# Centring of x2 for tiles 0 to 13 on GpSimd instead of VectorE, with new instruction orders

**Trace summary.** How to read it: one execution, slowest core, us unless ns; L and a number is a source line. 1 busy time by engine, 2 the same in 40 slices (tenths; PEclk the granted TensorE clock), 3 DMA queues, 4 the chain that set the end, 5 groups by cost and what they waited for, 6 DMA issues and landing times.

```text
span 257.9 us, 5663 instructions
## 1 busy us (share of the span) xinstructions
PE 249.1 (97%) x1632; PEld 225.6 (87%) x1641; DVE 236.4 (92%) x1016; ACT 213.6 (83%) x322; POOL 148.3 (57%) x231
## 2 busy tenths in 40 slices
PE   8999999999999999999999999999999999899975
PEld 8899999999989988999988988998898879778854
DVE  3765899999999999999999989999999999989995
ACT  2579465864549999999999989999998899799691
POOL 3366272204679537868976799187355589342712
PEclk9999999999999999999999999999999999999999
DMA  6992102000200003040180205003003133033011
GB/s 207 327 330 83 64 3 61 5 0 22 62 8 15 1 3 61 22 85 20 20 146 0 71 14 104 22 3 81 4 12 72 41 84 43 3 94 85 7 41 62
DMA packets 25456, 15.40 MB, mean 60 GB/s; under 512 B 16272, under 2 KB 24464, under 8 KB 25424
## 3 DMA queue, kind: packets, MB, share of 16 engines
q1 hardware_dynamic: 24864, 14.24, 21.0%
q0 software_dynamic: 272, 0.79, 1.3%
q10 hardware_dynamic: 288, 0.00, 0.1%
HBM read 9.77 MB, written 2.10 MB: 46 GB/s over the span
## 4 chain that ended last, share of the span: by engine, by line
PE 57%; DVE 29%; issue 5%; DMA 4%; ACT 2%; SPq 1%; DVEq 1%; ACTq 0%
PE score L265 16%; DVE cand L1777 9%; PE bank L414 7%; PE bank L273 7%; PE bank L265 7%; DVE pT_low L1762 3%; PE bank L409 3%; PE bank L410 3%; PE bank L411 3%; DVE e_all L1810 3%; PE bank L469 3%; DMA wo_T<-in_L_xattn_Wo 3%; PE bank L445 2%; DVE g_max L1998 2%; DVE best L1787 2%
## 5 line engine op out<-in xcount | busy, mean ns | idle before, releaser
L1777 DVE MAX8 cand<-s_sb 128x8 f32<-128x50 f32 (+1 forms) x512 | 65.0, 201 | 5.0 <-ACT s_sb L1255 3.5
L265 PE MATMUL score<-k_high,q_low 128*128 128x400 f32 (+1 forms) x128 | 49.4, 386 | 0.0
L265 PE MATMUL score<-k_high,q_high 128*128 128x400 f32 (+1 forms) x128 | 44.1, 345 | 0.0
L265 PE MATMUL score<-k_low,q_high 128*128 128x400 f32 (+1 forms) x128 | 44.1, 345 | 0.0
L1255 ACT ACTIVATE s_sb<-score 128x400 f32<-128x400 f32 x64 | 31.5, 508 | 12.7 <-PE score L265 7.7
L414 PE MATMUL bank<-vo,pT 128*128 128x257 f32 (+1 forms) x160 | 38.9, 381 | 0.1
L409 PE MATMUL bank<-vo_high,pT_low 128*128 128x258 f32 x128 | 38.2, 298 | 0.0
L1032 POOL TENSOR_TENSOR g<-g,b_bc 128x512 f32<-128x512 f32 x24 | 30.7, 1295 | 11.6 <-ACT g L1336 11.6
L410 PE MATMUL bank<-vo_low,pT_high 128*128 128x258 f32 x128 | 36.2, 283 | 0.0
L411 PE MATMUL bank<-vo_high,pT_high 128*128 128x258 f32 x128 | 36.1, 282 | 0.0
L414 PEld LDWEIGHTS bank<-vo,pT 128*128 128x128 f32 (+1 forms) x160 | 28.6, 190 | 4.1 <-ACT pT L1311 0.8
(11 more groups left out here) (173 smaller groups left out, 627.5 us busy)
## 6 DMA issues: line engine op xcount, KB each, us to landing
x_in<-in_x SPq DMA_DIRECT2D x16, 128.0 KB, 2.5
w_sb<-in_L_ffn_w SPq DMA_DIRECT2D x2, 1024.0 KB, 10.5
x_res<-in_x SPq DMA_DIRECT2D x16, 128.0 KB, 2.3
out<-o_sb SPq DMA_DIRECT2D x16, 128.0 KB, 2.0
ctx_sb<-in_ctx SPq DMA_DIRECT2D x3, 400.0 KB, 7.0
b_bc<-in_L_ffn_b POOLq DMA_DIRECT2D x1, 512.0 KB, 3.8
ctx_sb<-in_ctx SPq DMA_DIRECT2D x1, 401.0 KB, 7.8
w_q<-in_L_xattn_Wq SPq DMA_DIRECT2D x1, 256.0 KB, 3.1
```

The lines of the kernel that those rows point to most:

```text
L265: ins = pe.matmul(out, a, b, start=(i == 0), stop=(i == len(steps) - 1))
L1777: ins = dve.max(cand[:, t % 2, k:CAND:PIECES], s_sb[:, t % 2, k * PIECE:end])
```

**Old kernel.**

| | before |
|---|---|
| median of 3 runs | 260.4 us (260.34 to 261.44) |
| the profiled execution's own time | 260.87 us |
| its span in the profile | 257.9 us |
| PE busy | 249.1 us (97%) |
| PEld busy | 225.6 us (87%) |
| DVE busy | 236.4 us (92%) |
| ACT busy | 213.6 us (83%) |
| POOL busy | 148.3 us (57%) |
| chain that ended last | PE 57%, DVE 29%, issue 5%, DMA 4%, ACT 2% |

**Reference program.**

```python
def _layernorm(x, axis=-1, eps=1e-05):
    m = jnp.mean(x, axis=axis, keepdims=True)
    v = jnp.var(x, axis=axis, keepdims=True)
    return (x - m) / jnp.sqrt(v + eps)
...
def bitlinear(x, w, b):
    xq = act_quant(rmsnorm(x))        # scale: 127 / max(|x|) of the row
    wq = weight_quant(w)              # to -1, 0, 1
    return jnp.einsum('bsd,fd->bsf', xq, wq) + b
...
x = x + _L0_xattn_ref(_layernorm(x, axis=-1), ctx_1024, 32, ...)   # top 32 of 1601 scores, softmax
x = x + _L0_ffn_ref(_layernorm(x, axis=-1), ...)                   # bitlinear, gelu, bitlinear
```

**Patch.** GpSimd gets a function `centre`, and its list calls it for tiles 0 to 13; VectorE's list keeps `centre(14)` and `centre(15)`. The sums and buffers stay the same. GpSimd's version waits, as VectorE's did, for the mean, and from tile 4 on also for `y1_ready`, that is for the quantising of the tile four before in the same buffer; VectorE's has the same wait added. Besides, the lists of all five engines are permuted; no other call is added or dropped.

```diff
@@ gpsimd @@
+            def centre(t):
+
+                u, v, base = t % 2, t % 4, t // 2 * X2S
+                pool.wait_ge(x2_step[u], base + 3)
+                if t >= 4:
+                    pool.wait_ge(y1_ready, t - 3)
+                pool.tensor_scalar(cen[:, v, :], x2[:, v, :], ln2_mv[:, v, 0:1], None, ALU.subtract).then_inc(x2_step[u], 1)
...
+            centre(12)
+            keep_residual(5, 1)
             residual(14)
             scales_2(5)
+            centre(13)
             scales_1(6)
             quantise_1(6, 0)
             quantise_1(6, 1)
...
@@ vector, centre(t) @@
                 dve.wait_ge(x2_step[u], base + 3)
+                dve.wait_ge(y1_ready, t - 3)
                 dve.tensor_scalar(cen[:, v, :], x2[:, v, :], ln2_mv[:, v, 0:1], None, ALU.subtract).then_inc(x2_step[u], 1)
...
@@ vector, the list around tile 13 @@
+            best_8(15, 0)
+            moments(13)
             leave_weights(14, 0)
-            moments(13)
+            mean_and_spread(13)
             output(8)
-            mean_and_spread(13)
-            best_8(15, 0)
-            centre(13)
+            centred_max(12)
             drop_8(15, 0)
+            negate_largest(15)
             centred_max(13)
-            negate_largest(15)
...
@@ tensor, one of its many permuted places @@
-            scores(0, 1)
             project_keys(3, 0)
             project_keys(3, 1)
+            scores(0, 1)
             project_values(0)
+            scores(0, 2)
+            scores(0, 3)
             project_values(1)
-            scores(0, 2)
             weight_mean()
-            scores(0, 3)
```

More of the change, by code:

```diff
@@ L555, in _ @@
             up(1, 0)
+            up(1, 1)
             scores(5, 1)
-            up(1, 1)
+            scores(5, 2)
             turn_weights(3, 2)
-            scores(5, 2)
+            turn_queries(3)
             scores(5, 3)
+            weighted(3, 0)
             turn_weights(3, 3)
-            weighted(3, 0)
-            turn_queries(3)
             weighted(3, 1)
@@ L602, in _ @@
             scores(8, 2)
+            scores(8, 3)
+            turn_weights(6, 2)
             down(1)
-            turn_weights(6, 2)
-            scores(8, 3)
             weighted(6, 0)
+            scores(9, 0)
             turn_weights(6, 3)
@@ L651, in _ @@
             scores(11, 1)
+            down(4)
+            weighted(9, 0)
+            turn_weights(9, 2)
             scores(11, 2)
-            down(4)
-            turn_weights(9, 2)
+            turn_queries(6)
+            turn_weights(9, 3)
             scores(11, 3)
-            turn_queries(6)
-            weighted(9, 0)
-            turn_weights(9, 3)
             weighted(9, 1)
@@ L688, in _ @@
             weighted(11, 0)
+            weighted(11, 1)
+            scores(14, 0)
             turn_weights(11, 2)
-            weighted(11, 1)
+            scores(14, 1)
             turn_weights(11, 3)
-            scores(14, 0)
-            scores(14, 1)
             weighted(11, 2)
+            turn_weights(12, 0)
             weighted(11, 3)
-            turn_weights(12, 0)
             turn_weights(12, 1)
+            down(7)
             scores(14, 2)
+            turn_weights(12, 2)
+            weighted(12, 0)
             scores(14, 3)
-            down(7)
-            weighted(12, 0)
-            turn_weights(12, 2)
+            turn_weights(12, 3)
             weighted(12, 1)
-            turn_weights(12, 3)
             weighted(12, 2)
@@ L833, in _ @@
             turn_counts(5)
+            load_x(5)
             turn_y2(0)
-            load_x(5)
+            load_residual(5)
             turn_counts(6)
-            load_residual(5)
+            store(0)
             turn_y2(1)
             load_residual(6)
-            load_residual(7)
             turn_counts(7)
             turn_y2(2)
-            store(0)
+            load_residual(7)
+            turn_y2(3)
+            load_residual(8)
             load_x(6)
-            load_residual(8)
-            turn_y2(3)
             turn_counts(8)
             load_x(7)
+            store(1)
+            store(2)
+            turn_y2(4)
+            turn_counts(9)
+            store(3)
             load_residual(9)
[L850 to L853, removed]
             turn_y2(5)
             turn_counts(10)
-            store(2)
+            load_residual(10)
+            turn_counts(11)
+            load_residual(11)
+            store(4)
             turn_y2(6)
-            store(3)
-            store(4)
-            turn_counts(11)
             turn_counts(12)
-            load_residual(11)
+            load_residual(12)
+            store(5)
             turn_y2(7)
-            load_residual(12)
+            load_residual(13)
+            store(6)
             turn_counts(13)
-            load_residual(13)
-            store(5)
-            store(6)
+            store(7)
+            load_residual(14)
             turn_y2(8)
-            load_residual(14)
+            turn_y2(9)
             turn_counts(14)
-            turn_y2(9)
+            load_residual(15)
+            turn_y2(10)
+            store(8)
             turn_counts(15)
[L874 to L877, removed]
+            turn_y2(11)
             store(9)
-            turn_y2(11)
             store(10)
@@ L1070, in _ @@
             normalise_scale(2)
+            load_ffn_biases()
             normalise(2, 0)
             split_queries(1)
+            ternary(1)
             normalise(2, 1)
             normalise_scale(3)
+            residual(0)
             residual(1)
-            split_queries(2)
-            residual(2)
             normalise(3, 0)
             normalise(3, 1)
-            ternary(1)
+            split_queries(2)
+            centre(0)
+            centre(1)
+            keep_residual(0, 0)
+            residual(2)
             scales_1(0)
@@ L1086, in _ @@
             add_bias(0, 1)
+            add_bias(1, 0)
+            add_bias(1, 1)
+            centre(2)
+            split_queries(3)
             residual(3)
             normalise_scale(4)
[L1089 to L1092, removed]
             normalise(4, 0)
             scales_2(0)
-            keep_residual(0, 0)
+            centre(3)
             scales_1(1)
+            residual(4)
             quantise_1(1, 0)
@@ L1110, in _ @@
             scales_2(1)
+            normalise(5, 0)
             dequant_2(1)
-            normalise(5, 0)
+            centre(4)
+            centre(5)
+            normalise(5, 1)
             scales_1(2)
@@ L1125, in _ @@
             normalise_scale(6)
+            keep_residual(1, 1)
+            centre(6)
             residual(7)
+            normalise(6, 0)
+            split_queries(5)
+            scales_2(2)
             residual(8)
-            split_queries(5)
-            normalise(6, 0)
-            scales_2(2)
             dequant_2(2)
             normalise(6, 1)
+            centre(7)
+            keep_residual(2, 0)
+            keep_residual(2, 1)
             scales_1(3)
-            keep_residual(2, 0)
             quantise_1(3, 0)
@@ L1137, in _ @@
             dequant_1(3)
-            keep_residual(2, 1)
-            keep_residual(3, 0)
             add_bias(6, 0)
-            residual(9)
             add_bias(6, 1)
-            residual(10)
             add_bias(7, 0)
             add_bias(7, 1)
+            residual(9)
+            normalise_scale(7)
+            centre(8)
+            normalise(7, 0)
+            keep_residual(3, 0)
             split_queries(6)
             scales_2(3)
+            centre(9)
             keep_residual(3, 1)
-            normalise_scale(7)
             scales_1(4)
+            normalise(7, 1)
             quantise_1(4, 0)
-            normalise(7, 0)
             quantise_1(4, 1)
             dequant_1(4)
+            residual(10)
             dequant_2(3)
-            normalise(7, 1)
             add_bias(8, 0)
@@ L1159, in _ @@
             add_bias(9, 0)
+            centre(10)
             add_bias(9, 1)
@@ L1163, in _ @@
             residual(11)
+            centre(11)
             keep_residual(4, 0)
@@ L1419, in _ @@
             take_keys(1, 1)
+            round_context(3)
             take_keys(2, 0)
             take_keys(2, 1)
+            copy_scores(0, 0)
+            take_keys(3, 0)
             sum_weights(0)
-            copy_scores(0, 0)
+            take_keys(3, 1)
+            copy_scores(0, 1)
             sum_weights(1)
-            take_keys(3, 0)
-            copy_scores(0, 1)
+            copy_scores(0, 2)
             take_values(0)
-            take_keys(3, 1)
-            copy_scores(0, 2)
+            take_values(1)
             copy_scores(0, 3)
-            take_values(1)
             copy_scores(1, 0)
@@ L1469, in _ @@
             take_weights(2, 3)
+            exp_all(3)
+            take_y1(0)
             copy_scores(4, 2)
-            take_y1(0)
+            hidden(0, 0)
             copy_scores(4, 3)
```

(263 more changed lines are left out.)

312 lines of the change are left out of this document (143 added, 169 removed).

**Estimate beforehand.** TensorE was taken to pace the middle and a chain through VectorE the end. Gains of 1.5 and 1.1 us, less 0.4 us for crossings, gave 260.4 - 2.2 = 258.2 us, range 255.3 to 261.7 us.

**After the run.** The edit cost 0.85% of the run time.

The kernel became slower: 262.94 us in the median of 16 runs (262.51 to 264.07), against 260.59 us for the kernel before, measured again beside it (259.78 to 262.92, 16 runs). The ratio is 1.0085, with a 95% interval of 1.0066 to 1.0103. The profiled execution took 262.95 us; its span is 260.9 us against 257.9 us.

What follows compares the result with a forecast made beforehand.

Steps and rivals of the forecast that it cites:

- 14 operations of about 0.50 us, by its quantising of the same shape: On GpSimd: the 14 moved centrings were to take about 0.50 us each, 7.0 us in all.
- GpSimd has time to spare: From 160 to 180 us: GpSimd has 7.65 us free, while TensorE and VectorE are busy for 19.86 and 19.35 us.
- 0.4 us for the added crossings of engines: Between mean and maximum: one more crossing of engines per moved centring, 0.4 us taken off the 2.6 us gain.
- The relief of VectorE by 8.6 us: On VectorE: 14 centrings removed at the mean of 0.615 us, 8.6 us of its time, little of which shows.
- The gain of 1.5 us from TensorE's hidden waits: First products of score chunks, 386 ns against 345: 1.5 us won of 5.3 us that look like hidden waits.
- The 1.1 us from the late centring on the chain: End of the kernel: a VectorE centring of 1.13 us at 210.64 us stands in the chain; about 1.1 us won.
- The strongest way to the other side: GpSimd's in-order list delays quantising; TensorE waits 0.5 us in each of seven pairs: 262.8 us; slower by over 0.5%: 0.21.

**Why the prediction was wrong.**

The prediction was 258.2 us, with a range of 255.3 to 261.7 us; measured were 262.94 us, outside the range and on the other side of the kernel before, which took 260.59 us beside it.

**The main cause is the operation that GpSimd was given.** A subtraction of a per-row value from a tile of 128 x 256 takes it 0.937 us, and the same centring as a multiplication and an addition takes 0.482 us; in GpSimd's timeline around 140 us, the next operation began 0.91 us after the one and 0.45 us after the other. With only that form changed, and all lists kept, the time fell from 262.94 to 259.76 us, where it can't be told from the kernel before (ratio 0.9993, 0.9958 to 1.0028). In a kernel with the same 14 centrings moved, but the calls otherwise in the order of before, the same edit took the time from 264.46 to 258.46 us. This is shown by runs.

**The step that failed** is "14 operations of about 0.50 us, by its quantising of the same shape". The shape was the same and the operation was not: quantising multiplies and adds, centring subtracts. The 14 operations came to 13.1 us of GpSimd's time instead of 7.0 us. No row of the trace before had a subtraction of that kind on GpSimd, and the prediction should have said that 0.50 us was a guess from a different operation.

**That GpSimd has time to spare** (7.65 us free in 20 us) was right, and was not what counted. What counts is when things come out of its in-order list. TensorE's weight loads waited for GpSimd's quantised tile and for the low part of the queries for 1.0 us (0.8 + 0.2) before and for 3.0 us (2.4 + 0.6) after, and VectorE's maximum then waits 1.7 us for the centring itself. With the multiplying form in the same lists these waits are 1.1 us and 0.3 us, so the long operation makes most of them; the sum had 0.4 us for the added crossings of engines. Part of it is where the operations fall: two normalisings on GpSimd took 2.19 and 2.23 us beside VectorE's masking instead of 0.55 us, and none did so with the multiplying form. This is not needed for a loss: with the subtracting form in the old order of calls no normalising took over 0.57 us, and the time was 264.46 us.

**The relief of VectorE by 8.6 us** was too large: its busy time fell from 236.4 to 231.2 us, by 5.2 us. Its centrings went from 9.8 us to 0.7 us, the two that it keeps, but other groups grew, the masking of the weights from 30.1 to 30.8 us, the count's comparison from 7.6 to 8.2 us, and several by 0.1 to 0.4 us.

**The gain of 1.5 us from TensorE's hidden waits** before score products was expected from VectorE's relief, and that did not bring it. The first products became 9 ns shorter, 1.2 us over 128, but they are as short (376 ns) with the new lists and all centrings on VectorE, and stay long (385 ns) with the centrings moved in the old lists. So this comes with the new order of calls, and the 376 ns stand in a kernel that took 262.55 us: that the size is near the forecast is luck. The 1.1 us from the late centring on the chain did not come, since the chain of after holds a centring of 0.91 us on GpSimd in its place.

**The strongest way to the other side**, that the longer route over GpSimd's in-order list makes TensorE wait for the quantised tile, was named with 262.8 us. The wait is there, five times and 2.4 us in all, where the forecast had 0.5 us in each of seven pairs. But it needs the long operation: over the same route with the short one the time can't be told from that of the kernel before. That 262.8 us lies so near the 262.94 us measured is luck, as its sum also counts 1.1 us won at the end.

**The new lists**, the permuted order of calls, were given no price of their own, and should have been. With the centrings left on VectorE they take 262.55 us against 260.60 us before (1.0063, 1.0029 to 1.0098), so they cost when VectorE keeps the work that they were laid to be without. With the move in its multiplying form the old lists, in the order of the kernel before, take 258.46 us and the new ones 259.76 us. The intervals of these two ratios (0.9904 to 0.9972 and 0.9958 to 1.0028) touch, but eight of the ten runs in the old lists were faster than all ten in the new. With the subtracting form it is the other way round, 264.46 us in the old lists and 262.94 us in the new, and there too the intervals touch. So the new lists seem to soften the long operation and to cost about 1.3 us with the short one, and a right price for the operation alone would not have made 258.2 us come true; which of their many permutations does this was not tried.

The predicted 258.2 us is close to the 258.46 us of the move in the old lists with an operation of 0.48 us. That kernel has the length of operation that the sum used, and not the new lists, which the sum left out. But its first score products took 385 ns, so the 1.5 us that the sum took from them did not come there as reasoned; what its gain is made of was not worked out, and the agreement is in part luck. It is not the change that was made.

**What to carry to other kernels.**

Price an operation that moves to another engine by a row of that engine with the same operation, not only the same shape; where there is none, measure it first, or write it with operations that have a row. An engine with much idle time can still be the wrong place for work, when its list is in order and other engines wait on what stands behind. Part a change that moves work and permutes the lists into its halves before judging either: here the move alone, in the old order of calls, makes the kernel 0.6% faster if it is written as a multiplication and an addition and 1.4% slower as a subtraction, and the whole change was 0.85% slower.

**What the runs showed of the hardware.**

A tile subtraction with a per-row value on GpSimd is slow: for 128 x 256 it took 0.937 us alone and 1.162 us with a multiplication by 1.0 behind it, while a multiplication and an addition took 0.482 us. A per-row value does not by itself make it slow: the normalising, which adds one per-row value and multiplies by another, has a median of 0.55 us for the same shape. The subtraction of two tiles shows no such cost: for 128 x 512 its difference of queries took 1.28 us where nothing held it, about as long as its addition of biases of that size, 1.29 us. Why the one form is slow was not found.

For the fast form, 256 columns took 0.482 us and 8 columns 0.280 us, so 248 columns cost 0.20 us, or 0.8 ns each by these two lengths. The Trainium skill, in "GPSIMD Engine Reference", section 4.1 "Engine selection", says in its row on elementwise additions, multiplications and maxima of a tile that GpSimd runs those with one input at roughly line rate. No run here shows what the line rate is; the multiplying form has the 0.8 ns a column to set beside it, and the subtracting form took nearly twice as long for the same columns, 0.937 us, so for it the measurement decides.

GpSimd and VectorE held each other up in places. In the kernel after, GpSimd's normalising took 2.23 us instead of 0.55 us when it began at 141.23 us, within VectorE's masking of the weights (141.14 us, for 1.90 us), and its 128 x 2 scaling took 1.64 us at 73.43 us beside a masking from 73.01 to 75.02 us, where its shortest took 0.19 us. In the kernel before, a centring on VectorE took 1.57 us instead of 0.36 us at 67.21 us, and ended within 0.2 us of a GpSimd operation that ran from 66.73 to 68.63 us. The Trainium skill, in "SBUF — State Buffer", section "SBUF: two separate sides", tells of a pair of ports that the two share, taken for the whole instruction by whichever began first, where VectorE's operation has two inputs in SBUF or runs in a mode that uses both ports. The masking reads two tiles, and its two rows agree; the centring's row agrees if it ran in such a mode, which the trace does not show.
